# Two graph-attention layers: TensorE's add-backs of a step ahead of the next step's differences

### What does this kernel compute?

```python
# x: 4096 x 64, adj: 4096 x 4096 of 0 and 1
def _L1_gnn_ref(atom_embeddings, edges, Qw, Qb, Kw, Kb, Vw, Vb, a, Pw, Pb):
    Q = atom_embeddings @ Qw + Qb              # likewise K and V: 4096 x 512
    S1 = jnp.einsum('id,kdh->ikh', Q, A1)      # 8 edge types k, 8 heads h
    S2 = jnp.einsum('jd,kdh->jkh', K, A2)
    kidx = jnp.clip(edges, 0, nb - 1)
    e = S1[rows[:, None], kidx] + S2[rows[None, :], kidx]
    e = jnp.where(valid, jax.nn.leaky_relu(e, negative_slope=0.2), 0.0)
    attn = jax.nn.softmax(e, axis=1)
    Vh = V.reshape(n, h, d)
    out = jnp.einsum('ijh,jhd->ihd', attn, Vh).reshape(n, h * d)
    return out @ Pw + Pb
x = _layernorm(x + _L0_gnn_ref(x, adj, L0_gnn_W, L0_gnn_a), axis=-1)
x = _layernorm(x + _L1_gnn_ref(x, adj, ...), axis=-1)
```

### What does the change do?

In TensorE's loop the add-backs of step s are issued ahead of the differences of step s + 1. All waits, operands and counts of instructions stay as they are, and so does the place of the multiplication.

```diff
                 differences(0)
                 for s in range(STEPS1 + BEHIND):
+                    if s < STEPS1:
+                        add_back(s)
                     if s + 1 < STEPS1:
                         differences(s + 1)
-                    if s < STEPS1:
-                        add_back(s)
                     if s >= BEHIND:
                         multiply(s - BEHIND)
```

### What does the profiler show before the change?

How to read it: one execution, slowest core, us unless ns; L and a number is a source line. 1 busy time by engine, 2 the same in 40 slices (tenths; PEclk the granted TensorE clock), 3 DMA queues, 4 the chain that set the end, 5 groups by cost and what they waited for, 6 DMA issues and landing times.

```text
span 2034.7 us, 28504 instructions
## 1 busy us (share of the span) xinstructions
PE 1873.2 (92%) x10817; PEld 588.1 (29%) x10817; DVE 1757.7 (86%) x1454; ACT 1406.3 (69%) x1518; POOL 1135.3 (56%) x1045
## 2 busy tenths in 40 slices
PE   5999999833999999999999999999999999999963
PEld 3333333630222222222222222222222222222233
DVE  4889889542999999999999999999999999999968
ACT  2889889311777777777777777777777777777720
POOL 0000000002777777777777777777777777777710
PEclk9999999655999999999999999999999999999988
DMA  7878774006221313122121312222121213211141
GB/s 226 281 254 285 258 258 140 11 18 120 62 78 48 78 47 78 51 72 74 52 78 47 78 47 78 52 73 77 48 78 47 78 48 78 65 60 58 45 151 46
DMA packets 176581, 194.47 MB, mean 96 GB/s; under 512 B 20348, under 2 KB 137084, under 8 KB 175996
## 3 DMA queue, kind: packets, MB, share of 16 engines
q1 hardware_dynamic: 151776, 165.50, 27.7%
q10 hardware_dynamic: 24668, 27.14, 4.0%
HBM read 164.68 MB, written 27.92 MB: 95 GB/s over the span
## 4 chain that ended last, share of the span: by engine, by line
PE 71%; DVE 3%; ACT 1%; SPq 1%; DMA 1%; issue 0%; DVEq 0%
PE l_ps L1469 51%; PE l_ps L1445 16%; PE l_ps L1455 4%; DVE o L1570 1%; DVE y L1609 1%; SPq L1207 1%; ACT l_ps L1334 1%; DMA i_table<-i_rows 0%; ACT acc_sb L1311 0%; DMA sums_in<-acc_t 0%; PE fin_ps L1560 0%; DMA acc_t<-acc_sb 0%; ACT xw_pair L1324 0%; SPq L1146 0%; DVE mean L1579 0%
## 5 line engine op out<-in xcount | busy, mean ns | idle before, releaser
L1400 DVE COPY_PREDICATED t_tile<-code_tile,l_ps 128x1024 f32<-128x1024 int8 x1024 | 1339.1, 1310 | 139.8 <-PE l_ps L1455 39.1
L1252 POOL TENSOR_SCALAR t_tile<-r_rows_sb,tau_f 128x1024 f32<-128x1024 f32 x1024 | 1129.0, 1114 | 395.2 <-PE l_ps L1469 333.7
L1334 ACT ACTIVATE l_ps<-l_ps 128x1024 f32<-128x1024 f32 x1024 | 1032.4, 1008 | 401.8 <-PE l_ps L1445 379.6
L1469 PE MATMUL l_ps<-t_tile,xw_pair 128*64 128x512 f32 x4096 | 1108.4, 620 | 0.0
L1445 PE MATMUL l_ps<-i_table,j_table 12*128 12x512 bf16 x2048 | 398.7, 386 | 43.7 <-DMA i_table<-i_rows 42.6
L1455 PE MATMUL l_ps<-i_table,j_table 6*128 6x512 bf16 x2048 | 398.7, 386 | 4.2 <-ACT l_ps L1334 3.4
L1445 PEld LDWEIGHTS l_ps<-i_table,j_table 12*128 12x128 bf16 x2048 | 96.3, 91 | 875.8 <-issue 478.0
L1469 PEld LDWEIGHTS l_ps<-t_tile,xw_pair 128*64 128x64 f32 x4096 | 203.2, 135 | 234.1 <-issue 232.7
L738 POOL MEMSET x_one<- 128x32 f32 x1 | 0.2, 153 | 368.9 <-POOLq L445 368.9
L528 ACT ACTIVATE code_t<-tp 128x2048 int8<-128x2048 bf16 x64 | 120.2, 1878 | 38.4 <-PE tp L591 36.5
L497 DVE SCALAR_TENSOR_TENSOR t<-code_t,dense 128x1024 f32<-128x1024 int8 x96 | 114.6, 1222 | 32.6 <-ACT code_t L528 32.3
(11 more groups left out here) (160 smaller groups left out, 484.5 us busy)
## 6 DMA issues: line engine op xcount, KB each, us to landing
raw<-in_adj SPq DMA_DIRECT2D x32, 2048.0 KB, 9.1
code_tile<-codes_t SPq DMA_DIRECT2D x512, 128.0 KB, 2.3
codes_t<-code_t ACTq DMA_DIRECT2D x64, 256.0 KB, 4.1
r_rows_sb<-r_rows SPq DMA_DIRECT2D x32, 512.0 KB, 10.8
acc_t<-acc_sb ACTq DMA_DIRECT2D x16, 512.0 KB, 10.2
sums_in<-acc_t SPq DMA_DIRECT2D x16, 512.0 KB, 5.7
j_table<-j_rows SPq DMA_DIRECT2D x4, 288.0 KB
xT_sb<-in_xT SPq DMA_DIRECT2D x1, 1024.0 KB, 15.3
```

The costliest lines, as they stand in the source:

```text
L1252: nc.gpsimd.tensor_scalar(t_tile[:, n % T_TILES, e, :], r0_rows[:, v % 2, e, :], NEVER, g.tau_f[:, jt, h:h + 1], ALU.min, ALU.max).then_in ...
L1334: nc.scalar.activation(half, half, ACT.Relu, scale=-1.0).then_inc(rectified, 1)
L1400: nc.vector.copy_predicated(t_tile[:, n % T_TILES, e, :], code_tile[:, n % CODE_TILES, :], slot[s % SLOTS1].rearrange("p c k -> p (c k)")) ...
L1469: last = nc.tensor.matmul(acc[e * F:(e + 1) * F, c, :], xw_pair[:, q % 2, jt, e, :], t_tile[:, n % T_TILES, e, c * BANK:(c + 1) * BANK], s ...
```

### How long did it take before?

| what | value |
|---|---|
| time, median of 3 runs | 2035.72 us (2033.67 to 2036.85) |
| profiled execution, its own time | 2036.44 us |
| profiled execution, its span | 2034.7 us |
| PE busy | 1873.2 us (92%) |
| DVE busy | 1757.7 us (86%) |
| ACT busy | 1406.3 us (69%) |
| POOL busy | 1135.3 us (56%) |
| chain that ended last | PE 71%, DVE 3%, ACT 1% |

### What was predicted before the run?

The prediction took the serial loop through the relu to bound the new order: 1.50 + 0.06 = 1.56 us a step, against 1.415. The 0.145 us times 1024 steps is 148 us, so 2036 + 148 = 2184 us, range 2150 to 2222.

### What happened to the run time?

The edit cost 6.0% of the run time.

| | before | after |
|---|---|---|
| time, median | 2036.28 us (2033.67 to 2039.52, 4 runs) | 2159.27 us (2157.43 to 2160.88, 4 runs) |
| span of the profiled execution | 2034.7 us | 2157.7 us |
| PE busy | 92% | 86% |
| DVE busy | 86% | 81% |

The kernel became slower by 123.0 us, ratio 1.0603 (95% interval 1.0585 to 1.0621).

A forecast was written before the change was run, and what follows sets the result against it.

The forecast's parts named there:

- The bound of the kernel before: Old order in layer 1: two steps share a loop of 1.50 + 0.32 + 1.01 = 2.83 us, 1.415 us each.
- the 1.39 us that the prediction added up: TensorE's own work in a step of the new order: 1.01 + 0.32 + 0.06 = 1.39 us, idle for the rest.
- its opening words: TensorE sets the pace of layer 1: busy 1297.12 of 1300 us, 917 steps of 1.42 us.
- From the add-backs to the next differences: Distance on TensorE in the new order, taken as 0.06 us; 0.10 us would give 2225 us.
- From differences to relu: Wait from differences to relu start, kept at 0.43 us within the 1.50 us latency; a sooner start would give some back.
- The strongest way to no loss: Differences-to-relu 0.43 us, mostly drain, falls 0.15 us or more: about 2015 to 2036 us; chances 0.03 faster, 0.03 within 0.2%.
- Nothing is given back: In each new step the selection (1.31 us) and the pool operation (1.11 us) have slack and give nothing back.

### Why was the prediction right, with two terms mis-sized?

**The main cause.** The change put the whole relu latency into every step. TensorE takes its instructions in order, so the differences of the next step, which need nothing from the relu, stand behind add-backs that wait for it. A step is then: differences, 0.47 us to the relu, 1.01 us of relu, 0.05 us to the add-backs, 0.01 us to the next differences, together 1.54 us. In the old order the next differences went in ahead of that wait, and two steps shared 2.83 us, 1.415 each. Over 1300 us of layer 1 the mean step grew from 1.418 to 1.542 us. In 1024 steps that is 127 us, and layer 1's first relu came 2.6 us sooner (488.3 against 490.9 us); measured were 123.0 us (2036.28 to 2159.27 us, ratio 1.0603).

**What shows it.** The relu alone was changed, in both orders, and the cost of the new order went with its length. With the relu split in two instructions (1.07 us in place of 1.01) the new order took 2221.8 us, 62.5 us more, and the old order 2067.1 us, 34.2 us more: about the whole latency (61 us) against half of it (31 us). With the relu left out on half of the columns (0.58 us) the new order took 1958.3 us and the old one 1956.5 us, so the gap of 123 us fell to 1.8 us: the serial loop, then 1.10 us, no longer fills TensorE's own 1.33 us.

The Trainium skill, in "PSUM — Partial Sum Buffer", section "Engine vs sequencer instructions", says that matmuls start and complete in program order, while weight loads may overlap matmuls in flight. The trace agrees: in the timeline of the changed kernel differences start 0.01 us behind the add-backs in front of them (1201.26 and 1201.25), though the selection that frees their slot ended at 1200.01 and the multiplication ahead could have been followed at 1201.05. TensorE is idle 116 of 1300 us.

**The bound of the kernel before: right.** The prediction said that the old loop, 1.50 us of latency, 0.32 to the multiplication and 1.01 to the next differences, makes 2.83 us for two steps, and that TensorE's 99.8% busy time hides it. The split relu confirmed it: steps of 1.48 and 1.41 us alternated, 2.89 us for two, the 0.06 us of latency counted once. The short relu showed what TensorE alone needs: 1.33 us, not 1.415, and not the 1.39 us that the prediction added up. So the loop that the prediction went on to describe set the pace, and not TensorE's work, as its opening words have it.

**From the add-backs to the next differences, taken as 0.06 us: mis-sized.** It measured 0.01 us. The 0.06 to 0.10 us that the trace before shows between the two parts was no distance of issue; the add-backs were waiting there for the end of the relu. In the old order with the short relu, where nothing waits, the same pair starts within 0.01 us. This took 0.05 us off the step. (In the timeline that the prediction pointed to, the shorter distance was 0.07 us, not 0.06; 0.06 stood in the chain of waits.) Four products in four different row groups start together: the Trainium skill, in "TensorE: Matmul & The Clock Gate", section "The mechanism" of Part 3, has such tiles start about 4 ns apart, and the rows here, 0.00 to 0.01 us, agree.

**From differences to relu, taken as the old 0.43 us: mis-sized.** It measured 0.46 to 0.47 us, so the relu starts later and not sooner. The two terms together make 1.54 us in place of 1.56, and 1024 x 0.02 = 20 us is most of the 25 us between the 2184 us predicted and the 2159 us measured. That the two misses have opposite signs was luck: with the first alone put right the sum gives 1.51 us a step and about 2133 us, below the range of 2150 to 2222 us.

**The strongest way to no loss, that those 0.43 us are mostly the drain of the multiplication ahead and fall by 0.15 us: refuted.** In the changed kernel, where TensorE idles before the pair and no multiplication drains, they rose by 0.03 to 0.04 us. With the short relu a multiplication is right ahead in both orders, and the distance is 0.43 us in the old one (1201.06 to 1201.49) and 0.46 us in the new (1201.82 to 1202.28). So those 0.03 us go with the add-backs entering just ahead of the differences, and the drain has no share that shows.

**Nothing is given back: right.** Selection, filling and relu kept their lengths to the nanosecond (1310, 1114, 1008), and their idle times grew by 125, 124 and 124 us.

### What carries over to other kernels?

In a queue that is served in order, an instruction that waits for another engine belongs behind everything that is already ready and that this other engine needs next. Before moving it, write the loop out with the start times of two or three steps: the latency divided by the steps it spans is what one step pays, and a lookahead lost by one place puts it into each. An engine that is busy 99.8% of the time can still be paced by such a loop: here TensorE's modelled busy time was full at 1.42 us a step, and a shorter relu brought the step to 1.33 us with the same matmuls. Whether the loop or the engine's own work is the bound shows when one operation of the loop is made longer or shorter.

### What was not expected of the hardware?

Two activations of 512 columns take 1.07 us back to back, against 1.01 us for one of 1024: the second starts 0.49 us after the first, which lasts 0.58 us. A single 512-column copy of 0.59 us, doubled, overstates the pair by 0.1 us.

In the profile after, TensorE twice waited 1.36 us for a relu. After the first wait its granted clock fell to half for some 7 us, after the second it stayed full:

```profile
892.38 0.39 PE L1455 MATMUL l_ps<-i_table,j_table 6*128 6x512 bf16 x2 [1.36 <-ACT l_ps L1334]
...
1290.07 0.39 PE L1455 MATMUL l_ps<-i_table,j_table 6*128 6x512 bf16 x2 [1.36 <-ACT l_ps L1334]
```

Windows of that profile (PE's busy time comes first, the granted clock is the third number from the end):

```profile
892.00:894.00 2.00, 1.49 (x12) 0.38 (x12) 1.12 (x1) 1.85 (x3) 1.33 (x2) 1.00 0.46 92
894.00:896.00 2.00, 2.00 (x8) 0.31 (x8) 1.48 (x2) 1.01 (x1) 0.00 (x0) 0.51 0.72 184
...
898.00:900.00 2.00, 2.00 (x8) 0.41 (x8) 0.82 (x2) 0.81 (x2) 0.68 (x1) 0.50 0.75 244
...
1292.00:1294.00 2.00, 1.87 (x12) 0.42 (x12) 1.66 (x2) 1.40 (x2) 0.88 (x1) 1.00 0.84 217
```

The level is 1.2 GHz (0.50) between two stretches at 2.4 GHz (1.00), and a multiplication took 1.98 us in it where it takes 1.08. Three steps took 7.21 us (893.92 to 901.13) in place of 3 x 1.54 = 4.62, so 2.6 us were lost. Three more profiles have two such waits each: 1.04 us in the kernel before, with no fall at either; 1.09 us with the split relu in the old order, with a fall at both; 1.42 us with the split relu in the new order, with a fall behind the second alone. So the length of the wait alone does not decide it, and the cause was not tried. The steady waits of 0.2 us a step left the clock at 1.00.
